# A fused attention and expert kernel: first rotary rows loaded and normalized beside the experts, later weight splits, a normalization on VectorE, and matrix products nobody reads

## The edit

- A new class FirstRows holds the first batch's rows, the identity, the norm's tiles and Wk and Wv on the other side of the on-chip memory. Its loads are issued at the start of the experts phase, and its statistics, power and normalization stand behind the last tile of the experts. The rotary phase issues Wq first.
- In the plain attention the second weight split of a batch moves from the end of the batch to behind the next batch's power.
- In the last batch of the plain attention VectorE normalizes all head outputs, where GpSimd normalized three of the four.
- Matrix products that nobody reads are added: 29 in the routing phase, 3 behind the experts' first transposes, 5 behind the rotary phase's first transposes, and one of 512 columns at each of the eight "out" places of the first preparation.

```diff
+class FirstRows:
+    def __init__(self, nc, ctx, x, ident, Wk, Wv):
+        self.nc = nc
+        self.xn = ctx.enter_context(nc.sbuf_tensor("a_xn", [P, TT, D], F32, side="right"))
+        self.idn = ctx.enter_context(nc.sbuf_tensor("a_idn", [P, P], F32, side="right"))
+        self.norm = LayerNorm(nc, ctx, "a_norm", side="right")
+        with ExitStack() as lent:
+            self.wkv = lent.enter_context(nc.sbuf_tensor("a_wkv", [P, KC, 2 * KV * HD], F32, side="right"))
...
+    def load(self, sp):
+        sp.dma_start(self.xn[:, :, :], self.rows).then_inc(self.x_in.sem, 16)
+        sp.dma_start(self.idn[:, :], self.ident).then_inc(self.idn_in, 16)
+        for half, weights in enumerate((self.Wk, self.Wv)):
+            sp.dma_start(self.wkv[:, :, half * KV * HD:(half + 1) * KV * HD],
+                         weights.rearrange("(c p) n -> p c n", p=P)).then_inc(self.kv_in, 16)
+    def raise_variance(self, pool):
+        self.norm.set_power(pool)
+        self.norm.raise_aggregate(pool, 0)
+    def normalize(self, dve):
+        dve.wait_ge(self.x_in.sem, self.x_in.at(0, 0))
+        for t in range(TT):
+            self.norm.row_statistics(self.xn, t)
+        self.norm.aggregate(dve, 0)
+        self.norm.apply(dve, 0, self.xn, self.xn, self.xn_done)
...
@@ rotary_attention_phase, sync
-            sp.dma_start(xn[:, :, :], rows[0]).then_inc(x_in.sem, 16)
-            sp.dma_start(idn[:, :], ident).then_inc(idn_in, 16)
-            sp.dma_start(wkv[:, :, 0:KV * HD], Wk.rearrange("(c p) n -> p c n", p=P)).then_inc(kv_in, 16)
-            sp.dma_start(wkv[:, :, KV * HD:], Wv.rearrange("(c p) n -> p c n", p=P)).then_inc(kv_in, 16)
+            sp.dma_start(wq[:, :, :], Wq.rearrange("(c p) n -> p c n", p=P)).then_inc(q_in, 16)
             sp.dma_start(positions, key_rows[1].partition_broadcast(P)).then_inc(staged, 16)
...
-            sp.dma_start(wq[:, :, :], Wq.rearrange("(c p) n -> p c n", p=P)).then_inc(q_in, 16)
@@ rotary_attention_phase, gpsimd
-            norm.set_power(pool)
-            norm.raise_aggregate(pool, 0)
-            pool.wait_ge(xn_done.sem, xn_done.at(0, TT - 1))
@@ rotary_attention_phase, vector
-            dve.wait_ge(x_in.sem, x_in.at(0, 0))
-            for t in range(TT):
-                norm.row_statistics(xn, t)
-            norm.aggregate(dve, 0)
-            norm.apply(dve, 0, xn, xn, xn_done)
             dve.wait_ge(kv_in, KV_LOADS)
@@ rotary_attention_phase, tensor
+            def keep_busy(count, what):
+                for _ in range(count):
+                    nc.tensor.matmul(psO[:, 0, 0:what.shape[1]], idn[:, :], what, start=True, stop=True)
...
                     if kind == "out":
+                        if before is None:
+                            pe.wait_ge(staged, STAGED)
+                            keep_busy(1, positions)
...
             for c in range(KC):
                 transpose(0, "x", c, c)
+            keep_busy(5, idn[:, :])
             prepare(0)
@@ plain_attention_phase, gpsimd
                 if more:
                     norm0.raise_aggregate(pool, b + 1)
                 if before:
+                    for n in chunks_of(b - 1)[1:]:
+                        split_chunk(n)
                     normalize(b - 1, QUADS - 1)
...
-                normalize(b, 0)
                 if more:
+                    normalize(b, 0)
                     low_part(b + 1, 2)
                     low_part(b + 1, 3)
+                    normalize(b, 1)
...
-                normalize(b, 1)
...
-                normalize(b, 2)
                 if more:
+                    normalize(b, 2)
                     if before:
                         finish_rows(b - 1)
-                    for n in chunks_of(b)[1:]:
-                        split_chunk(n)
@@ plain_attention_phase, vector
+            def normalize(b, quad):
+                dve.wait_ge(rsum_done.sem, rsum_done.at(b, quad))
+                nc.vector.tensor_tensor(oT[:, b % 2, quad, :], oT[:, b % 2, quad, :], rsum[:, :], ALU.mult)\
+                    .then_inc(norm_done.sem, 1)
...
                 elif at in ((1, 3), (2, 1), (3, 1)):
                     invert_sums(b, at[0] - 1)
+                    normalize(b, at[0] - 1)
@@ routing_phase
+    WAITING = 29
+        unread = ctx.enter_context(nc.psum_tensor("r_unread", [P, 512], F32))
...
             route.count_rows(pe, 2, psR)
+            for _ in range(WAITING):
+                nc.tensor.matmul(unread[:, 0:D], route.tri[:, :], route.rw[:, :], start=True, stop=True)
@@ experts_phase
             sp.dma_start(b2_norm[:, :], offset.partition_broadcast(P)).then_inc(consts_in, 16)
+            first_rows.load(sp)
             tiles(sp, step)
...
             tiles(pool, step)
+            first_rows.raise_variance(pool)
...
             tiles(dve, step)
+            first_rows.normalize(dve)
...
             transpose_tile(0, 0)
+            for _ in range(3):
+                nc.tensor.matmul(psY[:, 0, 0:D], weights.route.tri[:, :], weights.route.rw[:, :], start=True, stop=True)
             pe.wait_ge(weights.w2_in, 2 * NE * 16)
```

More of the change, by code:

```diff
@@ L64, with __init__ @@
 class LayerNorm:
-    def __init__(self, nc, ctx, name, count=TT, turns=1):
+    def __init__(self, nc, ctx, name, count=TT, turns=1, side=None):
         def sb(what, shape):
-            return ctx.enter_context(nc.sbuf_tensor(f"{name}_{what}", shape, F32))
+            return ctx.enter_context(nc.sbuf_tensor(f"{name}_{what}", shape, F32, side=side))
         self.nc, self.count = nc, count
@@ L129, in apply, with rotary_attention_phase @@
                                          ALU.subtract, ALU.mult).then_inc(applied.sem, 1)
-def rotary_attention_phase(nc, x, Wq, Wk, Wv, Wo, rope, slopes, slope_parts, key_rows, ident, place, sorted_z,
-                           result):
+class FirstRows:
[6 more added lines that the diff above has]
+            self.wkv = lent.enter_context(nc.sbuf_tensor("a_wkv", [P, KC, 2 * KV * HD], F32, side="right"))
+        self.x_in = Signal(ctx, nc, "a_x_in", 1, step=16)
+        self.xn_done = Signal(ctx, nc, "a_xn_done", TT)
+        self.idn_in, self.kv_in = (ctx.enter_context(nc.semaphore("a_" + n)) for n in ("idn_in", "kv_in"))
+        self.rows, self.ident, self.Wk, self.Wv = x.rearrange("b (t p) d -> b p t d", p=P)[0], ident, Wk, Wv
+    def load(self, sp):
[13 more added lines that the diff above has]
+        self.norm.apply(dve, 0, self.xn, self.xn, self.xn_done)
+def rotary_attention_phase(nc, first_rows, x, Wq, Wo, rope, slopes, slope_parts, key_rows, place, sorted_z, result):
     QB = H * HD // 512
@@ L186, in rotary_attention_phase @@
         alibi = sb("alibi", [P, H, S], BF16)
-        idn = sb("idn", [P, P])
         ones = sb("ones", [P, HALF])
-        xn = sb("xn", [P, TT, D])
-        norm = LayerNorm(nc, ctx, "a_norm")
+        xn, idn, norm, wkv = first_rows.xn, first_rows.idn, first_rows.norm, first_rows.wkv[:, :, :]
         xH, xL = (sb(n, [P, KC, S], F32R) for n in ("xH", "xL"))
@@ L204, in rotary_attention_phase @@
         wq = probs[:, 8:12, :].rearrange("p k n -> p (k n)").rearrange("p (c n) -> p c n", c=KC)
-        wkv = probs[:, 12:14, :]
         junk = sb("junk", [P, 2, S], BF16)
@@ L215, in rotary_attention_phase @@
         acc = sb("acc", [P, TT, D])
-        fed = sb("fed", [P, TT, D])
+        fed = ctx.enter_context(nc.sbuf_tensor("a_fed", [P, TT, D], F32, side="right"))
         rows_of = sb("rows_of", [P, TT], I32)
@@ L223, in rotary_attention_phase @@
         staged = ctx.enter_context(nc.semaphore("a_staged"))
-        idn_in = ctx.enter_context(nc.semaphore("a_idn_in"))
-        kv_in = ctx.enter_context(nc.semaphore("a_kv_in"))
+        idn_in, kv_in = first_rows.idn_in, first_rows.kv_in
         q_in = ctx.enter_context(nc.semaphore("a_q_in"))
@@ L237, in rotary_attention_phase @@
         STAGED, KV_LOADS, WO_LOADS = 5 * 16, 2 * 16, 2 * GRP * 16
-        x_in = sig("x_in", 1, step=16)
-        xn_done = sig("xn_done", TT)
+        x_in, xn_done = first_rows.x_in, first_rows.xn_done
         xT_ps = sig("xT_ps", KC)
@@ L1506, in _ @@
             invert_sums(B - 1, QUADS - 1)
-            dve.wait_ge(rsum_done.sem, rsum_done.at(B - 1, QUADS - 1))
-            last_heads = oT[:, (B - 1) % 2, QUADS - 1, :]
-            nc.vector.tensor_tensor(last_heads, last_heads, rsum[:, :], ALU.mult).then_inc(norm_done.sem, 1)
+            normalize(B - 1, QUADS - 1)
             for t in range(TT):
@@ L1936, in _, with experts_phase @@
             route.find_tiles(dve)
-def experts_phase(nc, weights, gain, offset, sorted_rows):
+def experts_phase(nc, weights, first_rows, gain, offset, sorted_rows):
     MC = FF // P
@@ L2222, in block_program @@
             weights.make_room(routed)
+            first_rows = FirstRows(nc, ctx, x, consts["ident"], *(ins["L0_attn_" + n] for n in ("Wk", "Wv")))
             routing_phase(nc, x1, sorted_rows, route, weights, w["b2"])
[L2224 to L2227, removed]
```

(3 more changed lines are left out.)

## The computation

```python
xn = layernorm(x)
x  = x + rotary_attention(xn, Wq, Wk, Wv, Wo) + ffn(xn, ...)

def rotary_attention(x, Wq, Wk, Wv, Wo):          # 16 heads of 64, 4 key heads
    q, k, v = rope(x @ Wq), rope(x @ Wk), x @ Wv
    attn = softmax(q @ k.T / 8 + slopes * (key_pos - query_pos))
    return (attn @ v) @ Wo

def ffn(src, ...):                                # 16 heads of 16, then experts
    q, k, v = src @ Wq + bq, src @ Wk + bk, src @ Wv + bv
    attn = (softmax(q @ k.T / 4) @ v) @ Wo + bo
    x = layernorm(src + attn) * ln1_g + ln1_b
    e = floor(x @ router_w + router_b) mod 4      # one of 4 experts for each row
    y = relu(x @ W1[e] + b1[e]) @ W2[e] + b2[e]
    return layernorm(x + y) * ln2_g + ln2_b
```

## Baseline

| | us |
|---|---|
| median of 3 runs | 1951.32 (1950.38 to 1961.06) |
| profiled execution: its own time | 1956.04 |
| profiled execution: span | 1954.2 |
| PE (TensorE) busy | 1776.0 (91%) |
| DVE (VectorE) busy | 1302.0 (67%) |
| POOL (GpSimd) busy | 985.4 (50%) |
| ACT (ScalarE) busy | 828.7 (42%) |
| PE busy in 440 to 528 us, granted clock | 82.34 of 88, 0.98 |
| PE busy in 905 to 920 us, granted clock | 0.59 of 15, 0.50 |
| PE busy in 955 to 965 us, granted clock | 5.73 of 10, 0.50 |
| PE idle before the experts' first transposes (666.29 us) | 16.6 |

### One profiled run, no edit

How to read it: one execution, slowest core, us unless ns; L and a number is a source line. 1 busy time by engine, 2 the same in 40 slices (tenths; PEclk the granted TensorE clock), 3 DMA queues, 4 the chain that set the end, 5 groups by cost and what they waited for, 6 DMA issues and landing times.

```text
span 1954.2 us, 32195 instructions
## 1 busy us (share of the span) xinstructions
PE 1776.0 (91%) x11513; PEld 1057.9 (54%) x11514; DVE 1302.0 (67%) x2920; ACT 828.7 (42%) x1140; POOL 985.4 (50%) x645
## 2 busy tenths in 40 slices
PE   4989999999987399995799999999999999999998
PEld 2334334434443399995555646556565565654654
DVE  5767788778775477776765666656666577565760
ACT  2546556555543144443243341532524425244242
POOL 1133454355257144444467384573854738737464
PEclk7889999999988699997799999999999999999999
DMA  6547637646632655664000100101001010010100
GB/s 111 91 135 122 107 116 138 105 113 127 117 130 116 245 196 218 217 220 131 24 1 1 44 1 12 33 1 44 1 12 34 1 44 1 9 36 1 33 1 11
DMA packets 81440, 151.52 MB, mean 78 GB/s; under 512 B 11638, under 2 KB 55318, under 8 KB 75420
## 3 DMA queue, kind: packets, MB, share of 16 engines
q1 hardware_dynamic: 77980, 141.12, 27.9%
q0 software_dynamic: 3072, 8.39, 1.3%
q10 hardware_dynamic: 256, 0.26, 0.1%
HBM read 84.47 MB, written 39.85 MB: 64 GB/s over the span
## 4 chain that ended last, share of the span: by engine, by line
PE 42%; DVE 4%; POOL 3%; issue 2%; ACT 1%; DMA 0%; POOLq 0%; DVEq 0%; SPq 0%
PE a_psO L745 12%; PE a_psS L731 11%; PE a_psO L768 5%; PE a_psM L705 4%; PE a_psS L693 4%; PE a_psS L677 3%; PE a_psS L758 3%; DVE a_junk L551 2%; ACT a_probs L479 1%; POOL a_q_tok L366 1%; POOL a_k_tok L366 1%; DVE a_probs L521 1%; DVE a_probs L527 1%; POOL a_oT L389 0%; POOL a_probs L401 0%
## 5 line engine op out<-in xcount | busy, mean ns | idle before, releaser
L401 POOL TENSOR_TENSOR a_probs<-a_probs 128x1024 f32<-128x1024 f32 x144 | 341.7, 2400 | 294.1 <-PE a_psO L745 294.1
L551 DVE CUSTOM_DVE_ANT_0 a_junk<-a_psM,a_alibi 128x512 bf16<-128x512 f32 x512 | 333.2, 689 | 193.5 <-PE a_psM L705 193.5
L1349 DVE TENSOR_REDUCE f_n_tok<-f_psR 128x1 f32<-128x512 f32 x512 | 325.8, 682 | 99.7 <-PE f_psR L1584 96.8
L479 ACT ACTIVATE a_probs<-a_psS 128x1024 f32<-128x1024 f32 x256 | 248.8, 1024 | 271.6 <-PE a_psS L731 270.8
L1293 ACT ACTIVATE f_probs<-f_psS 128x1024 f32<-128x1024 f32 x256 | 248.0, 1023 | 143.7 <-PE f_psS L1603 140.1
L745 PE MATMUL a_psO<-a_probs,a_v 128*32 128x512 f32 x2048 | 244.0, 597 | 0.0
L1584 PE MATMUL f_psR<-f_kP,f_qP 48*128 48x512 f32 x512 | 167.4, 523 | 54.2 <-DVE f_n_tok L1349 34.9
L1584 PEld LDWEIGHTS f_psR<-f_kP,f_qP 48*128 48x128 f32 x512 | 66.0, 196 | 231.1 <-issue 103.7
L1616 PE MATMUL f_psO<-f_probs,f_v 128*32 128x512 f32 x1024 | 144.0, 636 | 1.8 <-issue 1.7
L705 PE MATMUL a_psM<-a_kH,a_qH 64*128 64x512 f32 x512 | 123.1, 476 | 23.9 <-DVE a_n_tok L551 23.4
L768 PE MATMUL a_psO<-a_wo,a_oT 128*128 128x256 f32 x512 | 125.3, 390 | 4.4 <-POOL a_oT L389 4.4
(11 more groups left out here) (212 smaller groups left out, 3535.2 us busy)
## 6 DMA issues: line engine op xcount, KB each, us to landing
w_w_high<-w_parts SPq DMA_DIRECT2D x23, 1024.0 KB, 5.6
w_w_low<-w_parts SPq DMA_DIRECT2D x23, 1024.0 KB, 7.6
sorted_rows<-f_zeros SPq DMA_DIRECT2D x6, 1408.0 KB, 5.6
f_kP<-f_high SPq DMA_DIRECT2D x64, 128.0 KB, 5.9
f_qP<-f_high SPq DMA_DIRECT2D x64, 128.0 KB, 7.6
f_w_raw<-in_L_ffn_W SPq DMA_DIRECT2D x16, 512.0 KB, 5.3
w_parts<-f_w_high SPq DMA_DIRECT2D x16, 512.0 KB, 2.7
w_parts<-f_w_low SPq DMA_DIRECT2D x16, 512.0 KB, 4.3
```

The lines of the kernel that those rows point to most:

```text
L401: nc.gpsimd.tensor_tensor(slots, slots, probs[:, first - GRP:first - GRP + 2, :], ALU.add).then_inc(added.sem, 1)
L479: nc.scalar.activation(probs[:, slots, :], psS[:, 2 * p:2 * p + 2, :], ACT.Exp).then_inc(exp_done.sem, 1)
L551: nc.vector.tensor_tensor_reduce(out=junk[:, a, :], in0=psM[:, a, :], in1=alibi[:, h, :], scale=1.0, scalar=-3.0e38, op0=ALU.add, op1=ALU.max,
L1349: nc.vector.tensor_reduce(n_tok[:, c, column:column + 1], psR[:, ring_bank("max", batch, u), :], AX.X, ALU.max, negate=True).then_inc(max_ ...
```

## Timing with the edit

Change in run time: -0.43%.

| | before | after |
|---|---|---|
| median of 15 runs, us | 1952.37 (1948.77 to 1961.06) | 1944.02 (1940.38 to 1954.46) |
| profiled execution: its own time, us | 1956.04 | 1943.90 |
| profiled execution: span, us | 1954.2 | 1942.1 |
| mean granted clock | 0.953 | 0.965 |
| PE (TensorE) busy, us | 1776.0 (91%) | 1792.1 (92%) |

The ratio after to before is 0.9957, with a 95% interval of 0.9944 to 0.9969: 8.4 us less by the medians, where 16 were forecast. The two profiled executions stand 12.1 us apart; that of before lies 3.7 us above its median. So the traces show where time went, and the medians show how much.

The account below looks back on a forecast made before the run. It took VectorE's waits as limiting in places, not everywhere, with TensorE running dry behind them in the plain attention. Gains of 8 + 3 + 4 + 0 + 1 = 16 us gave 1935 us, range 1926 to 1946.

Parts of the forecast that it names:

- GpSimd's weight splits moved behind the next batch's power: Plain attention: VectorE's wait for the next batch's power, 13.9 us over 7 times, mostly goes; 8 us counted as gained.
- The start of the rotary attention: Rows normalized beforehand let transposes start near 911 us, but slope constants land near 917; projection near 921, 3 us gained.
- The higher clock in the first maxima and scores of the rotary attention: Unread products in TensorE's gaps hold the clock: 0.3 us in each of eight periods, about 1.5 in first scores; 4 us.
- The 29 unread products of the routing: Before the experts: about 15 us of products in a 16.6 us gap; 1.7 us saved, perhaps lost to late start; 0.
- VectorE's normalizations in the last batch of the plain attention: Last batch of the plain attention: normalizing on VectorE frees TensorE's first output products, 1 us gained.

## Afterwards

### Why the prediction was wrong

The forecast was 16 us less and 1935 us in all. The kernel took 1944.02 us, 8.4 less: inside the stated range of 1926 to 1946, but half the gain, and within 0.5% of before, to which the prediction gave a chance of 0.17.

The main cause of the outcome: three gains came about much as forecast, 16.8 us together where 15 were put, and the change to the last batch of the plain attention took back 5.7 to 7.4 of them. VectorE's normalizations there took GpSimd's own products out from between its scatters, and beside the unbroken row of 21 scatters ScalarE and VectorE were released late. The kernel took 0.9957 of the time of before (0.9944 to 0.9969). With the three normalizations back on GpSimd it took 0.9928 (0.9901 to 0.9954), 5.7 us less than after the change; with them on VectorE and three GpSimd products that nobody reads between the scatters it took 0.9919 (0.9897 to 0.9941), 7.4 us less.

Point by point:

- GpSimd's weight splits moved behind the next batch's power, for which VectorE had waited: 8 us. This held. The kernel before with this move alone took 1945.84 us against 1953.80: 8.2 us, with an interval of 5 to 11. VectorE's waits for the power fell from 13.9 us in seven places to 1.2 us in one.
- The start of the rotary attention: 3 us and not 8, because VectorE still has to wait for the slope constants, which are loaded behind Wq. This held in its mechanism and was a little small. The rows were turned 12.6 us earlier, but VectorE waited 4.07 us for the constants, until 912.90 us. That is 6.5 us behind the start of the phase, where 6.4 was put (917 and 910.65 us). The four slope rows took 1.68 us instead of the 2.82 counted on, and from the start of the phase to the first projection it was 4.4 us less.
- The higher clock in the first maxima and scores of the rotary attention, held by unread products: 4 us. This held. From the first projection to TensorE's first products with the probabilities the time fell from 52.9 to 48.7 us, by 2.3 us in the maxima and 1.9 behind them. In 955 to 965 us the granted clock was 1.00, where it had been 0.50, and a pair of products took 0.50 instead of 0.79 us.
- The 29 unread products of the routing: 0, as 1.7 us saved by a warm clock and a late start of the experts cancel. This is undecided. The stretch from the first counts to the experts' second transposes grew by 2.0 us in the trace, and the clock saved nothing there: from the first to the second transposes it was 9.9 us before and after. No run shows the 1.7 us. Without the 29 products the stretch was 2.4 us shorter, yet the whole kernel took 0.9980 (0.9967 to 0.9993) and not less than 0.9957.
- VectorE's normalizations in the last batch of the plain attention free TensorE's first output products: 1 us gained. This is the step that failed, in its sign: 5.7 to 7.4 us were lost. It looked at what VectorE and TensorE do there, and took GpSimd's 1.28 us products for work that merely goes away. They stood between scatters. Between ScalarE's copies of the head outputs the last two groups of heads took 15.1 and 22.6 us, where they had taken 12.2 and 12.4, and VectorE began a copy 12.1 us after the product that it reads had begun. From the last of these copies to the routing's first counts 6.4 us came back, which leaves a net loss of 6.6 us in the trace. With the same normalizations on VectorE and all scatters moved behind the batch, the groups took 12.0 and 8.2 us and no such late release was seen.

The terms that were measured add up: 8.2 + 4.4 + 4.2 - 2.0 - 6.5 is 8.3 us, where 6.5 is about the middle of 5.7 and 7.4; the medians say 8.4. That they meet so closely is luck, as the first term alone may be off by 3 us. The terms for the rotary start, the clock and the routing come from traces, not from kernels of their own, but they repeat: in the four other kernels that keep all unread products it was 48.7 to 48.9 us from the first projection to the first products with the probabilities, and 29.1 to 29.9 from the first counts to the experts' second transposes, where the kernel before took 52.9 and 27.5. What the splits gave cannot be read from one pair of traces: in the seven kernels with the moved splits ScalarE's first copy in the last batch came anywhere from 555.3 to 562.6 us, with the same work ahead of it.

What was not settled is by what mechanism scatters hold back the others. The scatters' transfers are not what fills the time: the DMA engines were busy 0.19 of it in 585 to 625 us. Nor do ScalarE's instructions take longer: two activations of 128x1024 took 1.94 us in both traces. Only the moment of their release is late, and each late instruction reads a product of TensorE. As the profile models the ends of matrix products, it cannot say whether the products or their signals were late. Nor was it tried which of the three products between the scatters matters, whether a mere delay of the scatters would do, or how many in a row are harmless. With rows of 5, 8 and 12 such waits ahead of VectorE's sums behind the last copy came to 3.7, 10.1, 12.2 and 0 us in four kernels, so rows of this length are not always free.

### What to carry to other kernels

An instruction that is moved off an engine with slack can have had a second effect there: look at what stands on both sides of it. If those are issues of indirect transfers, it is worth trying to keep a product between them, as it was here. A sum of five parts that comes out at half says little; here one kernel with the largest part alone and one with the most doubtful part undone showed where it had gone. A wait that the trace puts down to no instruction is worth setting beside what every other engine did in that stretch, GpSimd's transfers too.

### What the runs showed of the hardware

Beside a row of 21 scatters from GpSimd, one about every 1.3 us, ScalarE and VectorE waited up to 8.1 and 15.5 us for releases that no instruction explains, all of them for products of TensorE, and one copy of VectorE began 11.5 us after the end of the product that it reads (606.56 + 0.59, and 618.66). Two groups of heads took 3 and 10 us longer. Three added products of 1.29 us brought the groups back to 12.0 and 12.2 us, and where no scatters ran beside the groups no such wait was seen. The Trainium skill, page "SBUF — State Buffer", section "Who interferes with whom", states that a DMA never contends with a compute engine. For the length of the instructions the traces agree (1.94 us for a pair of activations before and after). The time between them did grow beside the row of scatters; whether that is such a contention or something else that comes with the scatters, no run here shows.

Keeping TensorE busy with unread products behind its first transposes and at the "out" places lifted the granted clock in 905 to 920 us from 0.50 to 0.62 and in 955 to 965 us from 0.50 to 1.00. In the routing the same means did not pay in the trace: the granted clock was back at 0.50 from 661 to 667 us, when the experts began. The medians of the kernel without them say the opposite, so this is open.
